# A hybrid convolution and attention block on one core: squares moved to GpSimd, a layernorm product kept in PSUM

## The chip, the cores and the metric

One core of one Trainium2 chip runs the whole program. The metric is the device time of one execution in microseconds, the median of several runs. TensorE (PE), VectorE (DVE), ScalarE (ACT), GpSimd (POOL) and SyncE (SP) each run their own queue of instructions in order; they meet at semaphores.

## The reference, cut to what matters

```python
def _ln_t(v, eps=1e-05):
    return (v - mean(v, -1)) / sqrt(var(v, -1) + eps)

x = x + nnmf_conv2d(relu(layernorm(x)), w_nnmf)    # 25 iterations of two 3x3 convolutions
xl = transpose(x)                                  # 8 images, 3136 tokens, 48 channels
h = layernorm_last(xl) * ln2_w + ln2_b             # layernorm "MLP"
xl = xl + gelu(h @ w1 + b1) @ w2 + b2              # 48 -> 192 -> 48
t = xl
q, k, v = split(_ln_t(t) @ Wqkv + bqkv)            # layernorm "ATTN", 6 heads of 8, no softmax
t = t + ((q @ k.T) * 8**-0.5 @ v) @ Wff + bff
y = q_acc(q_mul(_ln_t(t)) @ q_mul(W1).T) + ...     # layernorm "FFN", fp8 operands, fp16 sums
t = t + q_acc(q_mul(relu(y)) @ q_mul(W2).T) + ...
```

## The kernel before

The program has two parts. `nnmf` does the first layernorm and the 25 iterations, and ends at about 2,905 us. `layers`, which the change touches, does the rest.

`layers` takes the 8 images as 4 pairs. The two images of a pair stand side by side on the partitions (48 channels from partition 0, 48 from partition 64, `WIDE` = 112), and the 3136 tokens are cut into 8 chunks of 392 columns. Each chunk passes through stages, one stage a step: for pair a the stages `A_ADD` (0), `A_CENTRE`, `A_VAR`, `A_HIDDEN`, `A_OUT`, `A_VAR2`, `A_KV`, `A_VK` (7), and for the pair before it, b, the stages `B_APPLY` (0), `B_VAR`, `B_HIDDEN`, `B_OUT` (3). In step s, a stage with number n works on chunk s - n. A phase has 15 steps. The phases are (a = 0, no b), then three middle phases with both (a loop), then (no a, b = 3). So steps 6 to 9 of a middle phase have nearly every stage.

The order of work is written out by hand: each engine walks over the steps and does its stages in an order of its own. In a full step TensorE does: variance of FFN, `f2` of `B_OUT` (L1215), variance of MLP, apply (L1224), `f1` of `B_HIDDEN` (L1234), variance of ATTN, restore (L1243), centring (L1250), `vk` (L1257), `w2` (L1266), KV (L1277), `w1` (L1287). VectorE does: `r` (L1391), `t_attn` (L1396), `result` (L1402), normalisation of FFN into `quant`, copy of `t` (L1409), three `z` (L1415), the cast `act8` (L1421), normalisation of MLP into `normed_mlp`, `t` of `A_OUT` (L1428), two `keys_values` (L1438), normalisation of ATTN into `normed`. ScalarE does: `o` (L1124), a table load, Ln and Exp of FFN and the square of its estimate, `y` (L1134), the square of `t_attn`, Ln, Exp and square of MLP, the square of `t`, Ln, Exp and square of ATTN, a table load, three Gelu (L1151). GpSimd does: `scaled` of FFN, MLP and ATTN (L1068), `x_sum` (L1089), the square of the ATTN stream (L1073).

A layernorm is three things. A square of the centred stream goes through a matmul with ones, which leaves the sum of squares in a PSUM bank (L1198). Ln and Exp make of it an estimate `std0` of the reciprocal root. One Newton step corrects it: `newton` = (variance + eps) x `std0_sq` (L1366), then (1.5/KAPPA - `newton`) x `scaled` (L1372), where `scaled` is the stream times `std0`.

The PSUM banks are shared. Bank 0 is MLP's variance, bank 1 ATTN's, bank 2 FFN's; the KV matmuls write bank 2 with their first half and bank 0 with their second (`KV_BANKS = (2, 0)`). Five users take `OUT_BANK` in turn. Before TensorE writes a bank it waits for the last reader that `take` has noted down for it in this phase:

```python
def take(bank, done, count):
    if bank in reader:
        pe.wait_ge(*reader[bank])
    reader[bank] = (done, count)
```

Of the kernel before, what the change touches and what calls it, by code (L numbers as in the profile page):

```python
# [7 lines left out]
ACT = mybir.ActivationFunctionType  # L8
ALU = mybir.AluOpType
AX = mybir.AxisListType  # L10

IMAGES, CHANNELS, SIDE = 8, 48, 56
# [837 lines left out]
def layers(nc, x_dram, h_dram, out_dram, P):  # L850

    with ExitStack() as ctx:
# [14 lines left out]
        std0 = sb("std0", [WIDE, 3, 2, CHUNK])  # L867
        std0_sq = sb("std0_sq", [WIDE, 3, 2, CHUNK])
        scaled = sb("scaled", [WIDE, 3, 2, CHUNK])
        newton = sb("std_newton", [WIDE, 3, 2, CHUNK])  # L870
        normed_mlp = sb("normed_mlp", [WIDE, 2, CHUNK])
        normed = sb("normed", [WIDE, CHUNKS, CHUNK])
        quant = sb("quant", [WIDE, 2, CHUNK], FP8)
# [88 lines left out]
        with nc.Block() as block:  # L962
# [61 lines left out]
            @block.gpsimd  # L1024
            def _(pool):
                def fill(done, count, tile, value):

                    pool.memset(tile, value).then_inc(done, 1)
                    pool.wait_ge(done, count)


                fill(pool_fills, 1, h_in[32:SECOND], 0.0)

                fill(pair_sum, 1, pair_ones[:], 0.0)
                fill(pair_sum, 2, pair_ones[0:CHANNELS, 0:CHANNELS], 1.0)
                fill(pair_sum, 3, pair_ones[SECOND:WIDE, SECOND:WIDE], 1.0)
                fill(eye_ready, 1, eye[:], 0.0)
                pool.affine_select(out=eye[:], in_=eye[:], compare_op=ALU.not_equal, fill=1.0, base=0,
                                   pattern=[[-1, WIDE]], channel_multiplier=1).then_inc(eye_ready, 1)
                pool.wait_ge(eye_ready, 2)  # L1040
                fill(consts_ready, 1, consts[:, 0:1], EPS_LN)
                fill(consts_ready, 2, consts[:, 1:2], float(np.log(KAPPA)))

                fill(restoring_ready, 1, restoring[:], 0.0)
                for n, (first, width, row, along) in enumerate(((0, WIDE, 0, -1), (0, CHANNELS, WIDE, 0),
                                                                (SECOND, CHANNELS, WIDE + 1, 0))):
                    part = restoring[:, first:first + width]
                    pool.affine_select(out=part, in_=part, compare_op=ALU.not_equal, fill=1.0, base=-row,
                                       pattern=[[along, width]], channel_multiplier=1).then_inc(restoring_ready, 1)
                    pool.wait_ge(restoring_ready, n + 2)  # L1050
                for n, tile in enumerate(ZEROED[1]):
                    fill(pool_fills, n + 2, tile[:], 0.0)

                cells = head_mask[:].rearrange("p (h d) -> p h d", d=HEAD_DIM)
                fill(pool_fills, MASK_FILLED - 2, head_mask[:], HEAD_DIM ** -0.5)
                pool.affine_select(out=cells, in_=cells, compare_op=ALU.is_ge, fill=0.0, base=0,
                                   pattern=[[-HEAD_DIM, WIDE // HEAD_DIM], [0, HEAD_DIM]], channel_multiplier=1)\
                    .then_inc(pool_fills, 1)
                pool.wait_ge(pool_fills, MASK_FILLED - 1)
                pool.affine_select(out=cells, in_=cells, compare_op=ALU.is_ge, fill=0.0, base=HEAD_DIM - 1,  # L1060
                                   pattern=[[HEAD_DIM, WIDE // HEAD_DIM], [0, HEAD_DIM]], channel_multiplier=-1)\
                    .then_inc(pool_fills, 1)

                def layernorm(n, task, stream):

                    k, c, b = task
                    pool.wait_ge(LN[n]["std0"], c + 1)
                    pool.tensor_tensor(scaled[:, n, b], stream[0:WIDE, k], std0[:, n, b], ALU.mult).then_inc(LN[n]["scaled"], 1)  # L1068

                def squared(n, task, stream, ready):  # L1070
                    k, c, b = task
                    pool.wait_ge(ready, c + 1)
                    pool.tensor_tensor(square[:, n, b], stream[:, k], stream[:, k], ALU.mult).then_inc(LN[n]["square"], 1)  # L1073

                def phase(pair_a, pair_b):
                    for step in range(STEPS):
                        if task := chunk(step, B_VAR, pair_b):
                            layernorm(FFN, task, t_attn)
                        if task := chunk(step, A_VAR, pair_a):
                            layernorm(MLP, task, t)  # L1080
                        if task := chunk(step, A_VAR2, pair_a):
                            layernorm(ATTN, task, t)
                        if task := chunk(step, A_ADD, pair_a):
                            k, c, b = task
                            if k == 0:
                                pool.wait_ge(loaded, 64 * pair_a + 64)
                            if k >= 2:
                                pool.wait_ge(S["centred"], c - 1)
                            pool.tensor_tensor(by_block(x_sum[:, b]), x_in[:, :, k, :], by_block(h_in[:, k]), ALU.add)\  # L1089
                                .then_inc(S["x_added"], 1)  # L1090
                        if task := chunk(step, A_OUT, pair_a):
                            squared(ATTN, task, t, S["mlp_added"])

                phases(pool, phase)

            @block.scalar
            def _(act):
                act.wait_ge(consts_ready, 2)

                def squared(n, task, stream, ready):  # L1100
                    k, c, b = task
                    act.wait_ge(ready, c + 1)
                    act.activation(square[:, n, b], stream[:, k], ACT.Square).then_inc(LN[n]["square"], 1)

                def std(n, task):

                    k, c, b = task
                    act.wait_ge(LN[n]["var"], c + 1)
                    act.activation(std0[:, n, b], psum[0:WIDE, VAR_BANK + n, 0:CHUNK], ACT.Ln, scale=1.0 / CHANNELS,
                                   bias=consts[:, 0:1]).then_inc(LN[n]["log"], 1)  # L1110
                    act.wait_ge(LN[n]["log"], c + 1)
                    act.activation(std0[:, n, b], std0[:, n, b], ACT.Exp, scale=-0.5, bias=consts[:, 1:2])\
                        .then_inc(LN[n]["std0"], 1)
                    act.wait_ge(LN[n]["std0"], c + 1)
                    act.activation(std0_sq[:, n, b], std0[:, n, b], ACT.Square).then_inc(LN[n]["std0_sq"], 1)

                def phase(pair_a, pair_b):
                    log_exp_tables = False
                    for step in range(STEPS):
# [11 lines left out]
                        if task := chunk(step, B_HIDDEN, pair_b):  # L1131
# [1 line left out]
                            act.wait_ge(S["f_hidden"], c + 1)  # L1133
                            act.activation(y16[:, b], psum[0:2 * TILE, H_BANK:H_BANK + TILES, 0:CHUNK], ACT.Copy)\  # L1134
                                .then_inc(S["f_y16"], 1)
                        if task := chunk(step, B_APPLY, pair_b):
                            squared(FFN, task, t_attn, S["attn_added"])
                        if task := chunk(step, A_VAR, pair_a):
                            std(MLP, task)
                        if task := chunk(step, A_CENTRE, pair_a):  # L1140
                            squared(MLP, task, t, S["t_ready"])
                        if task := chunk(step, A_VAR2, pair_a):
                            std(ATTN, task)
                        if task := chunk(step, A_HIDDEN, pair_a):
# [12 lines left out]
            def _(pe):  # L1157
# [26 lines left out]
                def phase(pair_a, pair_b):  # L1184
# [8 lines left out]
                    def var(n, task):  # L1193

                        k, c, b = task
                        pe.wait_ge(LN[n]["square"], c + 1)
                        take(VAR_BANK + n, LN[n]["newton"], c + 1)
                        pe.matmul(psum[0:WIDE, VAR_BANK + n, 0:CHUNK], pair_ones[:], square[:, n, b], start=True, stop=True)\  # L1198
                            .then_inc(LN[n]["var"], 1)

# [99 lines left out]
            def _(dve):  # L1300
# [59 lines left out]
                def normalised(n, task, out):  # L1360

                    k, c, b = task
                    dve.wait_ge(LN[n]["std0_sq"], c + 1)
                    if k >= 2:
                        dve.wait_ge(LN[n]["normed"], c - 1)
                    dve.scalar_tensor_tensor(newton[:, n, b], psum[0:WIDE, VAR_BANK + n, 0:CHUNK], CHANNELS * EPS_LN,  # L1366
                                             std0_sq[:, n, b], ALU.add, ALU.mult).then_inc(LN[n]["newton"], 1)
                    if n == FFN:
                        dve.wait_ge(prepared, PREPARED)
                    dve.wait_ge(LN[n]["newton"], c + 1)  # L1370
                    dve.wait_ge(LN[n]["scaled"], c + 1)
                    dve.scalar_tensor_tensor(out, newton[:, n, b], 1.5 / KAPPA, scaled[:, n, b], ALU.subtract, ALU.mult,  # L1372
                                             reverse0=True, saturate=False if n == FFN else None).then_inc(LN[n]["normed"], 1)


# [113 lines left out]
```

## Time and profile before

| | |
|---|---|
| Median of 3 runs | 3467.68 us (3466.78 to 3469.49) |
| The profiled execution | 3468.55 us, span 3466.8 us |
| Mean granted clock of TensorE | 0.961 of full speed |
| Busy in the span: PE, DVE, ACT, POOL | 93%, 84%, 57%, 50% |
| The layers | from about 2930 us to the end of the span |

The profile lists busy time for each engine, the instructions in order of time with what ended the idle time before each, and a minimum, median and maximum for the instructions of one line. "TENSOR_TENSOR scaled<-t,std" reads the tiles `t` and `std0` and writes `scaled`; digits at the end of a name are left out. A wait is shown as "[us of idle <-engine, what it wrote, its line]".

### The profile page before, as it was taken

The page shows a single profiled execution, that of the slowest core. Times are in us where ns is not written, and L with a number is a line of the kernel's source. Part 1 is how long each engine was busy: PE and PEld are TensorE (multiplying, and loading weights), DVE is VectorE, ACT ScalarE, POOL GpSimd, SP SyncE. Part 2 cuts the span into 40 slices and gives each one's busy share as a digit, 9 for nine tenths or more (in the row PEclk, how much of TensorE's full clock was granted, in tenths as well). Part 3 has the DMA queues.
Part 4 walks back from the last instruction along what each step waited for, and adds up shares of the span by engine and source line. Part 5 has one row for each costly group of instructions (what it writes and reads, how often), then busy time and mean ns, then how long its engine had stood idle before and what let it go on. Part 6 is the DMA issues. An engine that isn't in the chain of part 4 may idle for free. (4 is left out here: it accounts for less than half of the span.)

```text
span 3466.8 us, 46686 instructions
## 1 busy us (share of the span) xinstructions
PE 3217.2 (93%) x16286; PEld 2638.8 (76%) x16286; DVE 2922.3 (84%) x3230; ACT 1966.2 (57%) x2430; POOL 1749.2 (50%) x810
## 2 busy tenths in 40 slices
PE   5748999999999999999999999999999994888886
PEld 3437888888888888888888888888888883544452
DVE  3956999999999999999999999999999996476663
ACT  3414555555555555555555555555555552797783
POOL 4644555555555555555555555555555553333330
PEclk8878999999999999999999999999999997999995
DMA  5000111111111111111111111111111114110200
GB/s 118 10 14 11 20 18 19 19 18 19 19 18 20 19 19 20 18 19 19 18 19 19 18 19 19 18 19 19 19 19 18 20 31 76 28 29 14 42 14 14
DMA packets 88109, 80.73 MB, mean 23 GB/s; under 512 B 43063, under 2 KB 86911, under 8 KB 86911
## 3 DMA queue, kind: packets, MB, share of 16 engines
q1 hardware_dynamic: 79806, 79.77, 14.8%
q10 hardware_dynamic: 8256, 0.38, 0.2%
q8 instruction: 25, 0.41, 0.0%
q14 instruction: 22, 0.17, 0.0%
HBM read 19.85 MB, written 14.49 MB: 10 GB/s over the span
## 5 line engine op out<-in xcount | busy, mean ns | idle before, releaser
L783 POOL TENSOR_TENSOR h_lo<-h,h_hi 120x1568 fp32r<-120x1568 f32 x192 | 635.3, 3309 | 1171.7 <-DVE group_sum L733 1143.0
L666 ACT ACTIVATE rinv<-banks,bias 96x784 f32<-96x784 f32 x384 | 350.7, 913 | 1113.0 <-PE banks L109 1095.4
L109 PE MATMUL banks<-ratio_hi,taps_hi 120*96 120x392 f32 x2412 | 844.4, 350 | 18.3 <-DVE ratio_lo L561 8.4
L109 PE MATMUL banks<-ratio_lo,taps_hi 120*96 120x392 f32 x2412 | 842.6, 349 | 0.0
L109 PE MATMUL banks<-ratio_hi,taps_lo 120*96 120x392 f32 x2412 | 840.4, 348 | 0.0
L109 PE MATMUL banks<-h_hi,taps_hi 120*96 120x392 f32 x2304 | 801.5, 348 | 22.9 <-POOL h_lo L783 13.1
L109 PE MATMUL banks<-h_hi,taps_lo 120*96 120x392 f32 x2304 | 800.5, 347 | 0.0
L109 PE MATMUL banks<-h_lo,taps_hi 120*96 120x392 f32 x2304 | 798.8, 347 | 0.0
L793 POOL TENSOR_TENSOR ratio_lo<-ratio,ratio_hi 120x1568 fp32r<-120x1568 f32 x192 | 633.7, 3300 | 0.6 <-ACT ratio_hi L702 0.6
L763 DVE TENSOR_TENSOR h<-h,snorm 96x1568 f32<-96x1568 f32 x192 | 568.2, 2959 | 0.1
L714 DVE SCALAR_TENSOR_TENSOR banks<-banks,rinv 96x784 f32<-96x784 f32 x384 | 374.4, 975 | 182.2 <-ACT rinv L669 182.2
L109 PEld LDWEIGHTS banks<-ratio_hi,taps_hi 120*96 120x96 f32 x2412 | 394.5, 164 | 92.6 <-issue 13.0
L109 PEld LDWEIGHTS banks<-ratio_lo,taps_hi 120*96 120x96 f32 x2412 | 394.3, 163 | 53.0
L109 PEld LDWEIGHTS banks<-ratio_hi,taps_lo 120*96 120x96 f32 x2412 | 395.6, 164 | 49.9 <-issue 0.5
L109 PEld LDWEIGHTS banks<-h_hi,taps_hi 120*96 120x96 f32 x2304 | 374.6, 163 | 73.6 <-issue 24.1
L109 PEld LDWEIGHTS banks<-h_lo,taps_hi 120*96 120x96 f32 x2304 | 375.0, 163 | 50.8
L109 PEld LDWEIGHTS banks<-h_hi,taps_lo 120*96 120x96 f32 x2304 | 375.5, 163 | 49.5
L717 DVE SCALAR_TENSOR_TENSOR banks<-banks,rinv 96x784 f32<-96x784 f32 x384 | 375.6, 978 | 13.2
L758 DVE TENSOR_TENSOR h<-banks,h 96x784 f32<-96x784 f32 x384 | 353.4, 958 | 4.6 <-PE banks L109 4.5
L752 DVE TENSOR_TENSOR ratio<-banks,xn 96x784 f32<-96x784 f32 x384 | 353.3, 959 | 0.0
L669 ACT ACTIVATE rinv<-rinv 96x784 f32<-96x784 f32 x384 | 330.1, 860 | 12.2
L680 ACT ACTIVATE h_hi<-h 120x1568 fp32r<-120x1568 f32 x192 | 288.0, 1500 | 7.0 <-PEq L184 7.0
(202 smaller groups left out, 3629.9 us busy)
## 6 DMA issues: line engine op xcount, KB each, us to landing
ratio<-ratio SPq DMA_DIRECT2D x400, 63.0 KB
h<-h SPq DMA_DIRECT2D x384, 63.0 KB
xn<-x_scratch SPq DMA_DIRECT2D x32, 147.0 KB
h_scratch<-h SPq DMA_DIRECT2D x64, 73.5 KB
x_in<-in_x SPq DMA_DIRECT2D x8, 588.0 KB, 9.5
h_in<-h_scratch SPq DMA_DIRECT2D x8, 588.0 KB, 13.1
out<-result SPq DMA_DIRECT2D x8, 588.0 KB, 6.4
x_scratch<-in_x SPq DMA_DIRECT2D x8, 294.0 KB, 6.2
```

The source lines that it names most:

```text
L109: last = pe.matmul(out, T[taps][:, kind, t, :], v[:, g * BLOCKS:(g + 1) * BLOCKS, at:at + SIDE], start=(n == 0), stop=(n == 3 * TAPS - 1))
L666: act.activation(half(rinv, k), bank_half(RECON, k), ACT.Ln, bias=bias[:, 1:2])\
L669: act.activation(half(rinv, k), half(rinv, k), ACT.Exp, scale=-1.0).then_inc(S["rinv_ready"], 1)
L680: act.activation(h_hi[:, n % 2, :, 1:1 + SIDE], rows_of(h[:, n]), ACT.Copy).then_inc(S["h_hi_ready"], 1)
L714: dve.scalar_tensor_tensor(bank_half(RECON, k), bank_half(RECON, k), EPS_NMF, half(rinv, k), ALU.add, ALU.mult).then_inc(S["product_ready" ...
L717: dve.scalar_tensor_tensor(bank_half(RECON, k), bank_half(RECON, k), 2.0, half(rinv, k), ALU.subtract, ALU.mult, reverse0=True).then_inc(S ...
L752: dve.tensor_tensor(half(ratio[0:CORE, n % 2], k), bank_half(RECON, k), half(xn[:, n], k), ALU.mult)\
L758: dve.tensor_tensor(half(h[0:CORE, n], k), bank_half(UPDATE, k), half(h[0:CORE, n], k), ALU.mult)\
L763: dve.tensor_tensor(h[0:CORE, n], h[0:CORE, n], snorm[:].unsqueeze(1).to_broadcast([CORE, GROUPS, BW]), ALU.mult).then_inc(S["h_ready"], 1)
L783: pool.tensor_tensor(h_lo[:, n % 2, :, 1:1 + SIDE], rows_of(h[:, n]), h_hi[:, n % 2, :, 1:1 + SIDE].bitcast(F32), ALU.subtract).then_inc(S ...
L793: pool.tensor_tensor(ratio_lo[:, n % 2, :, 1:1 + SIDE], rows_of(ratio[:, n % 2]), ratio_hi[:, n % 2, :, 1:1 + SIDE].bitcast(F32), ALU.subt ...
```

## The change

All squares in the layers go to GpSimd. `std0_sq` was ScalarE's third instruction of each layernorm and becomes GpSimd's first, ahead of `scaled`. The squares of the streams of FFN and MLP leave ScalarE too; on GpSimd they stand behind FFN's `scaled`, and behind ATTN's `scaled`. The tile `newton` goes away: VectorE writes the product of variance and squared estimate back into the variance's own PSUM bank, and its next instruction reads it from there. So that bank has its last reader one instruction later, and TensorE's `take` in `var` notes "normed" where it noted "newton".

```diff
-        newton = sb("std_newton", [WIDE, 3, 2, CHUNK])
...
                     pool.wait_ge(LN[n]["std0"], c + 1)
+                    pool.tensor_tensor(std0_sq[:, n, b], std0[:, n, b], std0[:, n, b], ALU.mult).then_inc(LN[n]["std0_sq"], 1)
                     pool.tensor_tensor(scaled[:, n, b], stream[0:WIDE, k], std0[:, n, b], ALU.mult).then_inc(LN[n]["scaled"], 1)
...
                         if task := chunk(step, B_VAR, pair_b):
                             layernorm(FFN, task, t_attn)
+                        if task := chunk(step, B_APPLY, pair_b):
+                            squared(FFN, task, t_attn, S["attn_added"])
                         if task := chunk(step, A_VAR, pair_a):
                             layernorm(MLP, task, t)
                         if task := chunk(step, A_VAR2, pair_a):
                             layernorm(ATTN, task, t)
+                        if task := chunk(step, A_CENTRE, pair_a):
+                            squared(MLP, task, t, S["t_ready"])
...
-                def squared(n, task, stream, ready):
-                    k, c, b = task
-                    act.wait_ge(ready, c + 1)
-                    act.activation(square[:, n, b], stream[:, k], ACT.Square).then_inc(LN[n]["square"], 1)
...
-                    act.wait_ge(LN[n]["std0"], c + 1)
-                    act.activation(std0_sq[:, n, b], std0[:, n, b], ACT.Square).then_inc(LN[n]["std0_sq"], 1)
...
-                        if task := chunk(step, B_APPLY, pair_b):
-                            squared(FFN, task, t_attn, S["attn_added"])
...
-                        if task := chunk(step, A_CENTRE, pair_a):
-                            squared(MLP, task, t, S["t_ready"])
...
-                        take(VAR_BANK + n, LN[n]["newton"], c + 1)
+                        take(VAR_BANK + n, LN[n]["normed"], c + 1)
...
+                    variance = psum[0:WIDE, VAR_BANK + n, 0:CHUNK]
...
-                    dve.scalar_tensor_tensor(newton[:, n, b], psum[0:WIDE, VAR_BANK + n, 0:CHUNK], CHANNELS * EPS_LN,
+                    dve.scalar_tensor_tensor(variance, variance, CHANNELS * EPS_LN,
                                              std0_sq[:, n, b], ALU.add, ALU.mult).then_inc(LN[n]["newton"], 1)
...
-                    dve.scalar_tensor_tensor(out, newton[:, n, b], 1.5 / KAPPA, scaled[:, n, b], ALU.subtract, ALU.mult,
+                    dve.scalar_tensor_tensor(out, variance, 1.5 / KAPPA, scaled[:, n, b], ALU.subtract, ALU.mult,
                                              reverse0=True, saturate=False if n == FFN else None).then_inc(LN[n]["normed"], 1)
```

## Rows read from the trace of the kernel before

**Rows 1.** The page's head: busy time, share and instructions of each engine.

```profile
PE 3217.2 (93%) x16286; PEld 2638.8 (76%) x16286; DVE 2922.3 (84%) x3230; ACT 1966.2 (57%) x2430; POOL 1749.2 (50%) x810
```

**Rows 2.** Busy time by phase: stretch, length, PE, PEld, DVE, ACT, POOL, clock, DMA.

```profile
3263.10:3382.30 119.20, 102.65 (x375) 57.05 (x375) 77.76 (x140) 95.10 (x145) 39.98 (x39) 0.96 0.04 10
3382.30:3458.30 76.00, 51.55 (x96) 18.25 (x96) 32.27 (x72) 31.16 (x49) 8.13 (x8) 0.56 0.00 0
```

**Rows 3.** The same columns for steps 5, 7 and 9 of the third middle phase.

```profile
3299.76:3311.41 11.65, 9.83 (x31) 4.67 (x30) 9.30 (x16) 11.40 (x19) 5.14 (x5) 1.00 0.00 0
...
3324.05:3336.66 12.61, 11.86 (x48) 7.08 (x48) 9.85 (x17) 11.66 (x18) 5.17 (x5) 1.00 0.00 0
...
3348.39:3357.81 9.42, 9.42 (x41) 5.96 (x39) 6.16 (x13) 9.14 (x14) 3.37 (x3) 1.00 0.00 0
```

**Rows 4.** Timeline of step 7: start us, us, engine, line, what, idle before.

```profile
3324.05 0.92 PE L1224 MATMUL banks<-normed,mix 112*114 112x392 f32 x2
...
3325.93 0.62 ACT L1112 ACTIVATE std<-std,consts 112x392 f32<-112x392 f32 x1
...
3326.63 1.02 POOL L1068 TENSOR_TENSOR scaled<-t_attn,std 112x392 f32<-112x392 f32 x1 [4.26 <-ACT std L1112]
...
3327.95 0.57 DVE L1372 SCALAR_TENSOR_TENSOR quant<-std_newton,scaled 112x392 fp8e5<-112x392 f32 x1
...
3328.46 0.57 DVE L1409 COPY t<-banks 114x392 f32<-114x392 f32 x1
...
3329.08 0.62 ACT L1112 ACTIVATE std<-std,consts 112x392 f32<-112x392 f32 x1
...
3329.17 2.20 PE L1266 MATMUL banks<-act,w 128*114 128x392 f32 x6
...
3329.78 1.03 POOL L1068 TENSOR_TENSOR scaled<-t,std 112x392 f32<-112x392 f32 x1 [2.13 <-ACT std L1112]
3329.82 1.63 DVE L1421 CAST act<-z 128x1176 fp8e5<-128x1176 f16 x1
...
3331.37 0.55 DVE L1366 SCALAR_TENSOR_TENSOR std_newton<-banks,std_sq 112x392 f32<-112x392 f32 x1
...
3331.96 1.37 DVE L1372 SCALAR_TENSOR_TENSOR normed_mlp<-std_newton,scaled 112x392 f32<-112x392 f32 x1
3331.97 0.63 PEld L1277 LDWEIGHTS banks<-w_kv,normed 112*98 112x98 f32 x4 [0.22 <-DVE std_newton L1366]
...
3332.86 1.34 POOL L1089 TENSOR_TENSOR x_sum<-x_in,h_in 112x392 f32<-112x392 f32 x1
```

**Rows 5.** One line each: count, duration ns minimum/median/maximum, first and last start.

```profile
L1372 DVE SCALAR_TENSOR_TENSOR normed_mlp<-std_newton,scaled x32: 566/1291/1387, 2939.1 to 3353.5; 112x392 f32<-112x392 f32 x32
...
L1366 DVE SCALAR_TENSOR_TENSOR std_newton<-banks,std_sq x96: 549/556/569, 2938.4 to 3445.6; 112x392 f32<-112x392 f32 x96
...
L1073 POOL TENSOR_TENSOR square<-t x32: 832/839/1162, 2960.0 to 3369.4; 114x392 f32<-114x392 f32 x32
...
L1115 ACT ACTIVATE std_sq<-std x96: 529/530/534, 2937.9 to 3444.5; 112x392 f32<-112x392 f32 x96
...
L739 DVE SCALAR_TENSOR_TENSOR banks<-banks,sinv x192: 557/560/571, 326.4 to 2903.5; 96x392 f32<-96x392 f32 x192
...
L744 DVE SCALAR_TENSOR_TENSOR snorm<-banks,sinv x192: 560/562/565, 327.0 to 2904.1; 96x392 f32<-96x392 f32 x192
```

**Rows 6.** Timeline of step 3: three `z` and the GpSimd instruction beside them.

```profile
3284.80 1.88 DVE L1415 TENSOR_SCALAR z<-y,cols 128x392 f16<-128x392 f16 x3
...
3285.30 1.03 POOL L1089 TENSOR_TENSOR x_sum<-x_in,h_in 112x392 f32<-112x392 f32 x1
```

**Rows 7.** Timeline of a step of the last phase: variance matmul and `f2`.

```profile
3421.14 1.62 PE L1198 MATMUL banks<-square,pair_ones 114*112 114x392 f32 x2 [1.22 <-DVE std_newton L1366]
...
3423.32 1.20 PE L1215 MATMUL banks<-act,f 128*112 128x392 fp8e5 x3 [0.57 <-issue]
```

## The prediction, made before the change was run

> **What bounds the kernel now.** I read the page's head first [rows 1]: TensorE is busy for 93% of the span, VectorE 84%, ScalarE 57%, GpSimd 50%. These are averages over two different programs. The change touches only the second, the layers, so the next view is the busy time by phase of the layers [rows 2]: five phases, of which the three in the middle (119 us each, one row stands for them) run two pairs of images at once; the other row is the last phase. There ScalarE is busy for 95.10 of 119.2 us and GpSimd for 39.98. That looks like an invitation to move work from the one to the other. Whether it pays is decided inside a step, so the third view is the same table for single steps of the third middle phase [rows 3]. In step 7, 3324.05 to 3336.66, TensorE is busy 11.86 of 12.61 us and ScalarE 11.66; VectorE 9.85; GpSimd 5.17. TensorE has 0.75 us to give back, so a relieved ScalarE can shorten this step by no more than that.
>
> The fourth view is the timeline of that step [rows 4]; I count from the apply matmul at 3324.05 (T0). What paces it is a round trip of TensorE and VectorE through OUT_BANK: apply, t_attn, restore, result, then **the normalisation of FFN**, then the copy of t at T0+4.41, then `w2` at T0+5.12. Later the second half of the KV matmuls sits at T0+7.92 with "0.22 <- DVE std_newton": it writes bank 0, the variance bank of the MLP layernorm, and starts as soon as the product of this step's MLP layernorm has been made. ScalarE is not what that waits for.
>
> **The change, part by part.**
>
> *ScalarE loses five squares a full step.* 5 x 0.53 = 2.65 us [rows 5], most of it after the first Exp. Its chain from `o` through the table load to the FFN Exp (ends T0+2.50) is untouched, since the table load waits for `o`. The MLP Exp, which ended at T0+5.65, moves up by two squares to about T0+4.8, and the ATTN Exp to T0+6.0. Cover: ScalarE then idles until `hidden`, so this gives nothing by itself.
>
> *GpSimd gains them.* A square takes 0.84 us there [rows 5], `scaled` 1.02 and `x_sum` 1.03 undisturbed [rows 4, 6]. A full step becomes 6 x 0.84 + 3 x 1.02 + 1.0 = 9.1 us: under the step's length, so not a bound by throughput. The order of its queue is what counts: each `std0_sq` now stands ahead of `scaled`, and FFN's stream square ahead of everything of MLP.
>
> *FFN.* std0 at T0+2.50; square 2.55 to 3.39; `scaled` to 4.37 (before: 3.6). Newton fits under it, the estimate `quant` starts at 4.48 where before it started at 3.9. So the copy of t and `w2` come 0.58 us late, in each step that has both.
>
> *The variance product in PSUM.* Newton with both ends in PSUM is an instruction that the other program already has, L739 at 560 ns, and the second step from PSUM is L744 at 562 [rows 5]: against 556 and 566 nothing changes. The Trainium skill, "Perfetto Trace Analysis", section Optimizing Scalar/DVE Operations, puts VectorE's access overhead at about 125 ns for PSUM and 60 ns for SBUF. By that the two instructions would be some 0.13 us longer a layernorm, an estimate from that page; L744 beside L1372 shows no such difference, and I go by the rows.
>
> What it gains: L1372 read two SBUF tiles and was stretched to a median of 1291 ns for `normed_mlp`, while L1366, with one SBUF input, never left 549 to 569 [rows 5]. With its first input in PSUM I take 566. What it costs: the bank is held for longer. `take` now waits for "normed", so the KV half at T0+7.92 waits for the whole MLP normalisation, which ended at T0+9.28 even before [rows 4].
>
> *Who holds up whom.* GpSimd and VectorE's all-SBUF instructions shut each other out. The cast took 1.63 us with `scaled` beginning 0.04 us before it, and `x_sum` 1.34 behind the `normed_mlp` that had waited [rows 4]; three `z` took 1.88, with an `x_sum` slipped in between two of them [rows 6]. So with both queues full they take turns, one instruction each. Before, GpSimd was nearly empty there. Now it is full. From T0+4.37: FFN stream square to 5.18; MLP square to 5.99; z1 (ready at 5.50) to 6.25; MLP `scaled` to 7.26; z2 to 7.52; ATTN square to 8.36; z3 to 8.62; ATTN `scaled` to 9.63; cast to 10.40; Newton to 10.95; `normed_mlp` to 11.55. The KV half follows at about 11.6 instead of 7.92: **+3.7 us**. The 0.58 of above lies under it. VectorE's remaining work (t, two `keys_values`, ATTN: 2.9 us) ends before the next T0.
>
> *Sum.* Steps 6, 7 and 8 of a middle phase have FFN, MLP and KV: 3.7 + 3.7 + 3.6 = 11.0. Step 9 has no FFN and its `z` is early: only the square ahead of `scaled` and the wait for "normed" count, 1.2. Step 5 has no KV: there the next variance matmul waits for `normed_mlp` at 11.55, so the next T0 is 12.3 instead of 11.65 [rows 3], and 0.2 more as VectorE then comes late to `r`: 0.9. Steps 2 to 4 lose in the same way and are shorter, so less is hidden; bounds 0.9 each and 2.6 each (three waits of 0.84); I take 5.0 for the three. The first step pays the stream square 0.31 dearer and a square ahead of `scaled`, less what the stretched L1372 gives back: 1.0. The end of the phase, a bare chain, 0.6: 0.84 more for the square, less Newton's overlap. Together 19.7, times three: **59 us**. The first phase has no FFN, `z` or cast: four steps at 0.3, its end 0.6, its start 0.5: 2.3. In the last phase the variance matmul, which waited for Newton at 3421.14, waits 0.65 longer, and would then end 0.1 us after `f2` wants TensorE [rows 7]: 7 x 0.13 and the start: 2. Sum 63 us. The profiled execution took 3468.55 us (span 3466.8); the median shown is 3467.68. I predict **3530 us**, 1.8% slower.
>
> Bounds. If `z` and cast keep GpSimd out as a group (one wait for all four), the cast ends at about 8.5 and the KV half starts at 9.8: 1.9 instead of 3.7 a step, and the shorter steps lose half: 63 becomes some 38, 3506. Upwards, turns that fall worse (one more GpSimd instruction of 1.0 in each of 21 steps) make it 84, 3552. The forecast's own range is 3506 to 3552.
>
> **The rivals.**
>
> *Turns matter less* (0.17): VectorE's group wins and ScalarE's lead is used in the short steps: 3480 to 3506. For it: before, no `z` met two GpSimd instructions in a row. Against it: [rows 6].
>
> *The clock falls* (0.08). The granted clock is 1.00 in all steps of [rows 3] and 0.56 in the last phase [rows 2], where TensorE has gaps in every step. Now each of nine steps has a gap of 3.7 us ahead of some 4.2 us of matmuls up to the next T0. At the lower of the levels 1.2 and 2.4 GHz these take twice as long: 9 x 4.2 = 38, 3568. Against it: dense work around each gap.
>
> *Faster, 3450* (0.10): ScalarE ends last. Its 2.65 us come off the steps up to what TensorE has idle: 1.8 in step 5, 0.75 in step 7, 0 in step 9 [rows 3], and about 1.4 in the others, 6 a phase, 18 in all. That decides if `normed_mlp` is out by T0+7.92, so that the KV half waits as little as before; it needs VectorE free of GpSimd up to there. For it: the stretched L1372 is cured, 0.72 us each. The Trainium skill, "SBUF — State Buffer", section Who interferes with whom, speaks for this cure: an instruction of VectorE with at most one SBUF input, outside the two-port modes, does not contend with GpSimd. By that rule the trace agrees on L1366. Against it: 11.55 is far from 7.92.
>
> *No change* (0.05): the waits land in idle time, ScalarE's gain pays the rest: 3465.
>
> **How the numbers follow.** Forecast 0.60, the four rivals 0.17, 0.08, 0.10, 0.05. This kernel's runs differ by 0.08%; 0.2%, 7 us, is about what can be told from no change. Slower: 0.60 + 0.17 + 0.08 = 0.85; same 0.05; faster 0.10. The range 3480 to 3560 leaves out faster, same and the slow clock's upper part: a little under 2 in 10 with the tails of the forecast inside.
>
> **What would show it.** `std_sq` at 0.84 on GpSimd and ScalarE some 80 us less busy over the layers; L1372 at 566 throughout; `z` and cast stretched to 1 us and more apiece; the KV half waiting for `normed_mlp` L1372 with gaps of 3 to 4 us in steps 6 to 8; middle phases of about 139 us, the first and the last about 2 us longer each. I am wrong if the middle phases are shorter than 122 us, if `z` is not stretched, or if TensorE waits for a stream square rather than for bank 0.

## The result, and the profile after

The changed kernel takes 3548.36 us (median of 4 runs, 3542.78 to 3550.49) against 3467.38 us for the kernel before on the same chip: ratio 1.023, 95% interval 1.0212 to 1.0248, slower by 81 us. The forecast was 3530 in a range of 3480 to 3560. The profiled execution took 3547.66 us, its span 3545.9.

The page's head of the kernel after, columns as in [rows 1]:

```profile
PE 3255.1 (92%) x16286; PEld 2646.7 (75%) x16286; DVE 2938.0 (83%) x3230; ACT 1888.9 (53%) x2270; POOL 1878.0 (53%) x970
```

ScalarE lost 160 instructions and 77 us, GpSimd gained 160 and 129 us. TensorE has the same 16286 matmuls and is busy for 38 us more: the first sign that the clock takes part. The same table by phase, the second and third middle phases and the last one, as [rows 2]:

```profile
3172.30:3315.60 143.30, 114.43 (x374) 62.28 (x374) 83.57 (x141) 75.61 (x105) 73.34 (x80) 0.88 0.15 25
3315.60:3458.70 143.10, 114.67 (x374) 62.34 (x374) 83.13 (x140) 75.61 (x105) 73.38 (x80) 0.88 0.04 8
3458.70:3537.00 78.30, 50.78 (x96) 17.95 (x96) 32.43 (x74) 22.09 (x32) 20.92 (x24) 0.58 0.00 0
```

A middle phase takes 24 us more than in [rows 2], three times 24 = 72. The first phase ends only 4.6 us later than before (3029.2 against 3024.6), but in this execution `nnmf`, which the change does not touch, was done 2.1 us earlier (last start of L744 at 2902.0, shown below, against 2904.1 in [rows 5]); the first phase itself is 6.7 us longer. The last is 2.2 longer: 81 in all. Of the 24 us, 12 are idle time of TensorE (28.9 against 16.5) and 12 are the same matmuls running slower (114.4 against 102.65), at a granted clock of 0.88 instead of 0.96.

Steps 5, 7 and 9 of the second middle phase, columns as in [rows 3]:

```profile
3216.26:3229.59 13.33, 11.23 (x32) 5.49 (x31) 9.49 (x16) 9.27 (x14) 9.34 (x10) 0.87 0.00 0
...
3244.86:3261.77 16.91, 13.72 (x48) 7.83 (x48) 10.63 (x17) 9.23 (x13) 9.35 (x10) 0.90 0.29 48
...
3278.40:3289.10 10.70, 9.80 (x41) 5.93 (x39) 6.27 (x13) 8.23 (x12) 4.73 (x5) 1.00 0.00 0
```

From one `o` to the next, steps 3 to 9 grew by 3.5, 2.2, 1.7, 2.6, 4.3, 5.1 and 1.1 us; the start up to the first `o` by 1.1 and the end by 2.4. GpSimd is busy for 9.34 us of a full step (forecast 9.1), less than any full step lasts. The timeline of step 7 after, to be read against [rows 4] (T0 is now 3244.86):

```profile
3244.86 0.92 PE L1217 MATMUL banks<-normed,mix 112*114 112x392 f32 x2
...
3247.44 0.84 POOL L1067 TENSOR_TENSOR std_sq<-std 112x392 f32<-112x392 f32 x1 [5.91 <-ACT std L1111]
...
3249.38 0.57 DVE L1366 SCALAR_TENSOR_TENSOR quant<-banks,scaled 112x392 fp8e5<-112x392 f32 x1 [0.50 <-POOL scaled L1068]
...
3249.86 0.56 DVE L1403 COPY t<-banks 114x392 f32<-114x392 f32 x1
3250.00 0.85 POOL L1067 TENSOR_TENSOR std_sq<-std 112x392 f32<-112x392 f32 x1
...
3250.34 2.43 DVE L1409 TENSOR_SCALAR z<-y,cols 128x392 f16<-128x392 f16 x3
...
3250.80 1.04 POOL L1068 TENSOR_TENSOR scaled<-t,std 112x392 f32<-112x392 f32 x1
...
3251.80 0.85 POOL L1067 TENSOR_TENSOR std_sq<-std 112x392 f32<-112x392 f32 x1
...
3252.62 1.02 POOL L1068 TENSOR_TENSOR scaled<-t,std 112x392 f32<-112x392 f32 x1
3252.87 1.40 DVE L1415 CAST act<-z 128x1176 fp8e5<-128x1176 f16 x1
...
3254.79 0.57 DVE L1366 SCALAR_TENSOR_TENSOR normed_mlp<-banks,scaled 112x392 f32<-112x392 f32 x1
...
3255.41 1.07 PE L1270 MATMUL banks<-w_kv,normed 112*98 112x224 f32 x4 [1.88 <-DVE normed_mlp L1366]
...
3256.27 3.80 PE L1280 MATMUL banks<-normed_mlp,w 112*128 112x392 f32 x6
```

`quant` starts at T0+4.52 (forecast 4.48) and the copy of t at T0+5.00 (4.99). The second KV half waits for `normed_mlp`, as forecast, but starts at T0+10.55 and not at 11.6: 2.6 us later than before, not 3.7. Then `w1` (L1280) takes 3.80 us at a granted clock of 0.56, the lower level, where it takes 2.14 at 1.00: 1.66 more. Together that is the 4.3 of the step.

How `z` and GpSimd take turns is seen in the single instructions. The first line has the three `z` of step 7 (count, ns minimum/median/maximum, first and last start), the others are from step 4:

```profile
L1409 DVE TENSOR_SCALAR z<-y,cols x3: 628/893/1069, 3250.3 to 3251.9; 128x392 f16<-128x392 f16 x3
...
L1409 DVE TENSOR_SCALAR z<-y,cols x3: 892/1071/1596, 3208.6 to 3211.0; 128x392 f16<-128x392 f16 x3
...
3208.31 0.84 POOL L1067 TENSOR_TENSOR std_sq<-std 112x392 f32<-112x392 f32 x1
3208.64 3.40 DVE L1409 TENSOR_SCALAR z<-y,cols 128x392 f16<-128x392 f16 x3
3208.86 3.67 PE L1259 MATMUL banks<-act,w 128*114 128x392 f32 x6 [1.04 <-DVE t L1403]
3209.11 1.01 POOL L1068 TENSOR_TENSOR scaled<-t,std 112x392 f32<-112x392 f32 x1
3210.08 0.85 POOL L1073 TENSOR_TENSOR square<-t 114x392 f32<-114x392 f32 x1
3210.89 1.03 POOL L1093 TENSOR_TENSOR x_sum<-x_in,h_in 112x392 f32<-112x392 f32 x1
```

In step 7 the turns go one to one: each `z` ends about 0.12 us after one of GpSimd's instructions (0.63 of the first beside the rest of a `std_sq`, 1.07 beside a `scaled`, 0.89 beside a `std_sq`). GpSimd hardly notices: its four instructions follow each other without a gap, at 0.85, 1.04, 0.85 and 1.02 us where 0.84 and 1.02 are undisturbed. In step 4 the turns fall worse: the first `z` takes 1.60 us, beside the rest of a `std_sq` and the whole of the `scaled` after it. By line, after (count, ns minimum/median/maximum, first and last start), against [rows 5]:

```profile
L1366 DVE SCALAR_TENSOR_TENSOR normed_mlp<-banks,scaled x32: 565/567/569, 2938.4 to 3427.7; 112x392 f32<-112x392 f32 x32
...
L1409 DVE TENSOR_SCALAR z<-y,cols x96: 311/618/1874, 3043.9 to 3532.1; 128x392 f16<-128x392 f16 x96
...
L1415 DVE CAST act<-z x32: 772/998/1400, 3044.8 to 3532.5; 128x1176 fp8e5<-128x1176 f16 x32
...
L744 DVE SCALAR_TENSOR_TENSOR snorm<-banks,sinv x192: 561/561/564, 325.2 to 2902.0; 96x392 f32<-96x392 f32 x192
```

`normed_mlp` is cured of its stretch, from a median of 1291 to 567; the stretch has moved to `z` (317 before) and the cast (774 before). The end of the phase, after, which answers to the bare chain of the forecast:

```profile
3303.50 1.15 PE L1191 MATMUL banks<-square,pair_ones 114*112 114x392 f32 x2 [1.89 <-DVE normed L1366]
3304.44 1.70 PE L1250 MATMUL banks<-keys_values 98*112 98x112 f32 x8
...
3305.93 2.41 PE L1270 MATMUL banks<-w_kv,normed 112*98 112x224 f32 x8
```

The variance matmul waits 1.89 us, 0.6 more than before, which is the forecast term. What was not in it is what follows: the three groups take 1.15, 1.70 and 2.41 us where before they took 0.88, 0.95 and 1.68.

### The profile page after: what moved, and what is told of

Same layout as the page of the kernel before. It is cut to its first block and busy times, and to the rows that moved or that the text cites. A ratio compares the mean times of both kernels' runs of the same rounds, so it can differ in the third digit from the quotient of the medians.

```text
span 3545.9 us, 46688 instructions
## 1 busy us (share of the span) xinstructions
PE 3255.1 (92%) x16286; PEld 2646.7 (75%) x16286; DVE 2938.0 (83%) x3230; ACT 1888.9 (53%) x2270; POOL 1878.0 (53%) x970
```

## The experiments

The ratios are to the kernel before on the same chip, which took 3468.6, 3469.2 and 3468.0 us beside the runs p, f and g; "costs" are differences from these. The times of steps are from one `o` to the next in one middle phase of the profile; in the other two a single step of p2, p3 and f1 differs by up to 1.7 us.

| Run | us | ratio (95%) | middle phases | steps 6, 7, 8, 9 |
|---|---|---|---|---|
| before | 3467.4 | | 118.9, 119.1, 119.3 | 12.65, 12.65, 11.72, 9.42 |
| after | 3548.4 | 1.023 (1.0212 to 1.0248) | 143.1, 143.3, 143.2 | 15.26, 16.97, 16.79, 10.56 |
| p1 | 3488.8 | 1.0055 (1.0038 to 1.0072) | 125.6, 124.0, 126.6 | 13.27, 13.25, 12.19, 9.77 |
| p2 | 3518.5 | 1.0144 (1.0127 to 1.0161) | 134.1, 136.2, 130.9 | 14.85, 14.05, 12.6, 9.51 |
| p3 | 3494.3 | 1.0074 (1.0058 to 1.0091) | 127.2, 127.9, 128.0 | 12.88, 12.89, 11.72, 9.42 |
| p4 | 3534.7 | 1.019 (1.0173 to 1.0207) | 139.2, 139.0, 137.3 | 15.24, 15.01, 13.83, 9.51 |
| f1 | 3543.8 | 1.0217 (1.02 to 1.0234) | 137.0, 141.5, 138.5 | 15.05, 13.63, 13.12, 9.89 |
| f2 | 3535.7 | 1.0201 (1.0184 to 1.0218) | 137.8, 138.5, 137.8 | 14.31, 14.32, 12.5, 10.39 |
| f3 | 3490.9 | 1.0064 (1.0047 to 1.0081) | 127.5, 127.0, 128.4 | 12.76, 12.75, 11.72, 9.45 |
| f4 | 3539.4 | 1.0204 (1.0187 to 1.0222) | 142.6, 138.3, 139.4 | 15.3, 15.27, 15.11, 10.99 |
| g1 | 3529.5 | 1.0176 (1.0159 to 1.0193) | 136.7, 136.3, 136.7 | 15.06, 13.61, 13.12, 9.89 |
| g2 | 3528.8 | 1.0176 (1.0159 to 1.0193) | 135.8, 136.5, 136.5 | 14.84, 14.33, 12.49, 10.39 |
| g3 | 3517.4 | 1.014 (1.0123 to 1.0157) | 132.9, 133.0, 133.1 | 13.15, 13.15, 12.49, 10.23 |
| g4 | 3488.4 | 1.0055 (1.0039 to 1.0072) | 124.0, 126.6, 122.6 | 12.55, 12.55, 11.72, 9.52 |

**p1, the product in PSUM alone; every square where it was before.**

```diff
-                        take(VAR_BANK + n, LN[n]["newton"], c + 1)
+                        take(VAR_BANK + n, LN[n]["normed"], c + 1)
...
-                    dve.scalar_tensor_tensor(newton[:, n, b], psum[0:WIDE, VAR_BANK + n, 0:CHUNK], CHANNELS * EPS_LN,
+                    dve.scalar_tensor_tensor(variance, variance, CHANNELS * EPS_LN,
```

> The product kept in PSUM alone, all squares on ScalarE as before. My theory (the bank that is held for longer costs TensorE, since the second KV half waits for bank 0): slower by 6 to 14 us, 3474 to 3482; normed_mlp at 567 ns in every instance; the KV matmuls wait for normed_mlp some 0.5 us in steps 6 to 9 of each middle phase (12 steps), the variance matmul of ATTN 0.6 us more at the end of four phases. Rival (VectorE's cured stretch of 0.7 us pays): 3450 to 3465, no wait for normed_mlp on TensorE.

It cost 20 us, more than the 6 to 14 expected. Steps 6 to 8 lose 0.6, 0.6 and 0.5, and the KV half waits for `normed_mlp` 0.46, 0.45 and 0.23 us in them, about as expected; step 9 loses 0.35 without such a wait. Steps 3 and 4 lose 0.9 and, in two phases of three, 2.1, which was not expected, and whose cause no run isolates. The stretched instruction is cured here too, and the kernel is no faster for it.

**p2, the squares of the estimates alone on GpSimd.**

```diff
                     pool.wait_ge(LN[n]["std0"], c + 1)
+                    pool.tensor_tensor(std0_sq[:, n, b], std0[:, n, b], std0[:, n, b], ALU.mult).then_inc(LN[n]["std0_sq"], 1)
```

> Only the squares of the estimates go to GpSimd; the streams' squares stay on ScalarE and the product in SBUF. My theory (std_sq ahead of scaled delays quant, the copy of t and w2 by 0.6 us in each full step, and GpSimd has three instructions more to take turns with z and cast): slower by 20 to 40 us, 3487 to 3507. Rival (GpSimd's lateness is hidden as long as bank 0 is released at the product): within 7 us of before.

50 us, more than expected and the largest part. The first phase is 4.3 us longer here, 2.7 in p1 and 0.2 in p3, of 6.7 after.

**p3, the squares of FFN's and MLP's streams alone on GpSimd.**

```diff
+                        if task := chunk(step, B_APPLY, pair_b):
+                            squared(FFN, task, t_attn, S["attn_added"])
...
+                        if task := chunk(step, A_CENTRE, pair_a):
+                            squared(MLP, task, t, S["t_ready"])
```

> Only the squares of the FFN and MLP streams go to GpSimd; estimates stay on ScalarE and the product in SBUF. My theory (the squares stand in GpSimd's queue next to VectorE's z, and the variance matmul of MLP waits for them): slower by 5 to 25 us, 3472 to 3492; the starts of the phases 0.3 us later. Rival (the streams' squares are a step early and ScalarE is relieved): faster by up to 10 us, 3457.

26 us, a little above the expectation; 0.24 each in steps 6 and 7 and, in one phase, 1.7 in step 8; the rest lies ahead of step 6: the first `o` of a phase comes 2.1 to 2.8 us later, and steps 3 to 5 lose 4 to 5.5.

**p4, p2 and p3 together; the product stays in SBUF.**

> All squares on GpSimd, the product in SBUF as before, so that bank 0 is released at the product. My theory (GpSimd's full queue between VectorE's z, cast and the MLP normalisation is most of the loss, the held bank a small part): 3530 to 3545, slower than before by 62 to 78 us; the KV matmuls wait for std_newton about 2 us in steps 6 to 8, and normed_mlp is stretched to 1.3 us again. Rival (the held bank is the main loss): 3480 to 3500.

66 us, as expected. The details were not: the KV half waits for `std_newton` 1.1 us in steps 7 and 8 alone, not 2 in steps 6 to 8, and `normed_mlp` has a median of 0.61 us, not 1.3. The parts (20, 50, 26) sum to 96 and together cost 81: waits overlap. With the squares there, keeping the product in PSUM adds 13.6 us (14.8 when each kernel is set against the one before on its own chip), most of it where the forecast had it: steps 7 and 8 go from 15.01 and 13.83 to 16.97 and 16.79, step 9 from 9.51 to 10.56. But step 6 stays as it is, the end of a phase is 2.1 longer, and the start up to the first `o` 1.3 to 2.4 shorter.

**f1, the changed kernel with `w1` ahead of KV in every step.** TensorE's hidden products need `normed_mlp` but not bank 0; moved ahead of KV, they fill its wait.

```diff
+                        if task := chunk(step, A_HIDDEN, pair_a):
+                            k, c, b = task
+                            pe.wait_ge(LN[MLP]["normed"], c + 1)
+                            for m in range(TILES):
+                                take(H_BANK + m, gelu[m], c + 1)
+                                pe.matmul(psum[0:2 * TILE, H_BANK + m, 0:CHUNK], w1[:, m, :], normed_mlp[:, b],
+                                          start=True, stop=True).then_inc(S["hidden"], 1)
```

> The changed kernel, with TensorE's w1 matmuls (L1280) put ahead of the KV matmuls in each step, so that they fill the time in which the second KV half waits for normed_mlp. My theory (the wait at bank 0, and the lower clock behind it, is most of what steps 6 to 9 lose): 3510 to 3530; no wait of the KV matmuls for normed_mlp over 0.3 us in steps 6 to 8, these steps at 13.3 to 14 us. Rival (GpSimd and VectorE set the step whatever TensorE does meanwhile): 3540 to 3555.

The total missed and lies in the rival's range. Steps 7 to 9 behave as the theory says (steps 6 to 9 of the first middle phase take 51.7 us instead of 59.6), but the first phase is 6.6 us longer than after and the phases' ends are 1.8 to 6.5 longer. Step 6 takes 15.05 us, except in the third middle phase, where it takes 13.62. `w2` of step 6, first in the second middle phase and then in the third:

```profile
3237.72 3.76 PE L1259 MATMUL banks<-act,w 128*114 128x392 f32 x6 [1.33 <-DVE t L1403]
...
3380.74 2.20 PE L1259 MATMUL banks<-act,w 128*114 128x392 f32 x6 [1.34 <-DVE t L1403]
```

The wait ahead of it is the same; the granted clock is 0.57 in the one and 1.00 in the other.

**f2, the changed kernel with the normalisation of MLP ahead of `z` and the cast on VectorE.**

```diff
+                        if task := chunk(step, A_VAR, pair_a):
+                            normalised(MLP, task, normed_mlp[:, task[2]])
                         if task := chunk(step, B_HIDDEN, pair_b):
```

> The changed kernel, with VectorE's normalisation of MLP put ahead of z and the cast. My theory (the normalisation is late because it stands behind z and cast, which take turns with GpSimd): the KV wait is gone, steps 6 to 8 at 13.3 to 14.3 us, 3505 to 3530. Rival (GpSimd's own chain up to scaled is what is late): the wait stays over 1.5 us, 3535 to 3550.

A miss by total, which lies at the lower edge of the rival's range, though the wait that the rival expected to stay is gone: steps 6 to 9 together are 8 us shorter, but the first `o` of a phase comes up to 4.8 us later (22.6 instead of 17.8 from the phase's start), since `f2` of `B_OUT` then waits for a later cast.

**f3, the same order in the kernel before.**

> Control: the same order of VectorE in the kernel before. There z and cast meet one GpSimd instruction at most, so I expect no gain worth the name: 3461 to 3475. Rival (the order is better for any kernel, since the stretched normed_mlp moves off the KV matmuls): 3440 to 3460.

Slower by 22 us, outside both ranges: the first `o` of a middle phase comes 3.7 to 5.1 us later and step 3 takes 1.4 to 2.4 more, while steps 6 to 9 hardly move (12.76, 12.75, 11.72, 9.45). The order is not a gain of its own: it won 13 us in the changed kernel and lost 22 in the kernel before.

**f4, the changed kernel with spare matmuls in TensorE's waits.** They write a bank of hidden products that is free and are read by nobody: four or two ahead of `w2`, eight ahead of the second KV half. They add work and leave out none.

```diff
+                    def spare(count):
+                        pe.wait_ge(*reader[H_BANK])
+                        for _ in range(count):
+                            pe.matmul(psum[0:WIDE, H_BANK, 0:WIDE], pair_ones[0:WIDE], eye[:], start=True, stop=True)
...
+                                spare(4 if step < A_VK else 2)
...
+                                    spare(8)
```

> The changed kernel, with spare matmuls on TensorE that compute nothing used: 4 (2 in the steps with vk) ahead of w2 in steps 4 to 8 and 8 ahead of the second KV half in steps 6 to 9 of a middle phase, in the time in which TensorE waits anyway. If the lower granted clock behind these waits costs 1.6 us in each of steps 6 to 8, as w2 at 3.8 us and w1 at 3.8 us suggest: 3528 to 3538, w2 and w1 at 2.2 us in all of them. If the clock costs nothing that the next wait doesn't take back: 3545 to 3555.

9 us faster than after (11 when each is set against the kernel before on its own chip), between the two. TensorE in step 7 of this run:

```profile
3251.14 1.73 PE L1197 MATMUL banks<-eye,pair_ones 112*112 112x112 f32 x16
...
3253.25 1.00 PE L1279 MATMUL banks<-w_kv,normed 112*98 112x224 f32 x4 [0.37 <-DVE normed_mlp L1375]
3254.09 2.14 PE L1289 MATMUL banks<-normed_mlp,w 112*128 112x392 f32 x6
```

The wait is filled, `w1` is back at 2.14 us, and the step is 15.27 instead of 16.97. A whole phase of this run, and its spare matmuls in that phase (the second row's columns: busy us, mean ns, idle before):

```profile
3308.80:3448.20 139.40, 116.16 (x470) 69.06 (x470) 83.58 (x140) 75.61 (x105) 73.36 (x80) 0.93 0.04 9
```

```profile
L1197 PE MATMUL banks<-eye,pair_ones 112*112 112x112 f32 x96 | 10.9, 262 | 0.0
```

Without the 10.9 the kernel's own matmuls take 105.3 us: of the 12 us by which they were slower in a phase some 9 are gone, and this phase is 3.8 shorter (the three are 0.5, 5.0 and 3.8 shorter, 3.1 on average; their ends scatter, and from the first `o` to the last they are 3.9 to 4.4 shorter). The rest had lain in time that TensorE would have waited anyway: in step 6 `w2` is back at 2.23 us, and the step still takes 15.3, as the KV half then waits the longer. So the clock cost some 3 to 4 us a phase on the path, an estimate from this one run, in which the spare matmuls can also hold something up (step 9 is 0.4 longer).

**g1, as f1, but in steps 6 to 9 of the middle phases alone.**

> The changed kernel, with TensorE's hidden products (line 1280 of after) issued ahead of the KV half, in steps 6 to 9 of the middle phases alone, where two pairs of heads are in flight. If the wait for bank 0 at the KV half is what steps 6 to 8 lose, and the loss of the earlier run with this order in all steps lay in the other steps: 8 us less in each of three middle phases, steps 6 to 8 at about 15.0 or less, 13.6 and 13.1 us, and 3518 to 3530 in all. Rival, that what is won there is given back at the phase's end or in the next phase's start: 3540 or more.

The upper edge of the expectation: 19 us of the change's 81 come back. Step 8 of this run, hidden products first:

```profile
3260.62 2.14 PE L1200 MATMUL banks<-normed_mlp,w 112*128 112x392 f32 x6
...
3262.60 0.92 PE L1282 MATMUL banks<-w_kv,normed 112*98 112x224 f32 x4
...
3263.91 1.00 PE L1282 MATMUL banks<-w_kv,normed 112*98 112x224 f32 x4 [0.39 <-DVE normed_mlp L1372]
```

The wait, 2.36 us in step 8 after, is 0.39; in step 7, 1.88 after, none is left. `w1` stays at 2.14. Steps 6 to 9 give 7.9 us a phase; 1.4 of them are given back at the phase's end.

Step 6 gains only 0.2 here, as in two phases of f1. There the late `normed_mlp` and the slow `w2` hide each other (after, the KV half waits only 0.2 us in step 6, behind a `w2` of 3.82): f4 cures the second alone (15.3 us), g1 the first alone (15.06), and only where both are gone, in the third middle phase of f1, are 1.6 us won (13.62).

**g2, as f2, but from step 4 of the middle phases on.**

```diff
+                        early = pair_b is not None and step >= A_OUT
+                        if early and (task := chunk(step, A_VAR, pair_a)):
+                            normalised(MLP, task, normed_mlp[:, task[2]])
```

> The changed kernel, with the MLP's normalisation on VectorE ahead of the three z and the cast, from step 4 of the middle phases on alone. If the wait at the KV half is for a normalisation that is merely late behind z and the cast: about 10 us less in each middle phase, steps 6 to 9 at 14.3, 14.3, 12.5 and 10.4, and 3510 to 3526 in all, since the start of a phase, which lost 4.8 us when the order was changed in all steps, keeps its order. Rival, that later z and casts cost as much at the next steps' output matmuls: 3535 or more.

3 us above the expected range, and far from the rival: 20 us come back, as in g1, by another way to the same end. All waits of TensorE's matmuls for `normed_mlp` ahead of KV in the middle phases, first the kernel after, then g2 (us, times, longest):

```profile
PE banks L1270 <- DVE normed_mlp L1366: 16.0, 12, 2.4
```

```profile
PE banks L1270 <- DVE normed_mlp L1366: 1.2, 3, 0.4
```

**g3, g2 with the three `z` on ScalarE.**

```diff
+                                relu = act.activation(z16[:, b, m], y16[:, b, m], ACT.Relu, bias=col(F_B1 + m, 2 * TILE))
...
-                                relu = dve.tensor_scalar(z16[:, b, m], y16[:, b, m], col(F_B1 + m, 2 * TILE), 0.0,
-                                                         ALU.add, ALU.max)
```

> The kernel of the run before this one (normalisation ahead from step 4), and the three z of each step computed on ScalarE (Relu with the bias, behind ATTN's root and ahead of gelu), so that no z stands beside GpSimd's squares. If z taking turns with GpSimd's squares on VectorE is what makes steps 3 to 5 and the first output of a step late: a further 5 to 8 us less in each middle phase, 3490 to 3510 in all, and the casts of VectorE alone at 1.1 to 1.4 us. Rival, that ScalarE, with three more passes a step, makes gelu late instead: no better than the run before, 3515 or more.

11 us better than g2, where 18 or more were expected: the total is in the rival's range, but the run is better than the one before it, which the rival denied. Step 3 goes from 12.48 to 10.6 and steps 6 and 7 to 13.15, so `z` on VectorE does cost there. Steps 4 and 5 stay at 13.3, with no `z` on VectorE. In step 4 of this run:

```profile
3198.82 0.57 DVE L1374 SCALAR_TENSOR_TENSOR quant<-banks,scaled 112x392 fp8e5<-112x392 f32 x1 [0.50 <-POOL scaled L1068]
...
3200.00 3.85 PE L1267 MATMUL banks<-act,w 128*114 128x392 f32 x6 [1.53 <-DVE t L1411]
...
3203.65 2.22 PE L1288 MATMUL banks<-normed_mlp,w 112*128 112x392 f32 x6
```

`quant` still stands behind a square and `scaled` on GpSimd, so the copy of t and `w2` are late, and `w2` then takes 3.85 us where it took 2.20 before. `w1` starts when `w2` ends. So in steps 4 and 5 it is not `z` on VectorE that holds the time; that it is FFN's square and the clock behind it is argued from this timeline. In f4, where `w2` is at 2.23 us, they take 12.78 and 12.44, so the clock is part of it; a run of g3 with spare matmuls, which would split the two, was not made.

**g4, the kernel before with the squares of MLP's and ATTN's estimates alone on GpSimd.**

```diff
+                    if n != FFN:
+                        pool.tensor_tensor(std0_sq[:, n, b], std0[:, n, b], std0[:, n, b], ALU.mult).then_inc(LN[n]["std0_sq"], 1)
```

> The kernel before, with the squares of the estimates of the MLP and of ATTN alone on GpSimd; those of the FFN's estimate and of the residual streams stay on ScalarE, and the product of variance and estimate stays in SBUF. If what the estimates cost on GpSimd lies in the FFN's chain (square, quant, t copy, w2) and in GpSimd's full queue beside z: 3460 to 3480. Rival, that any square of an estimate on GpSimd delays z by its turn wherever it stands: 3485 to 3505, two thirds of what all three estimates cost (50 us).

20 us slower: above what I expected, below the 33 us that the rival's two thirds give, and inside the rival's range of totals. FFN's estimate is then worth some 30 of p2's 50, by difference. Steps 5 to 7 are even 0.1 to 0.4 us shorter than before; step 3 loses 1.8 to 2.3, step 4 0.5 to 1.5, and two of the three phases' ends 3.3. Step 3 of this run:

```profile
3296.71 1.30 DVE L1375 SCALAR_TENSOR_TENSOR normed_mlp<-std_newton,scaled 112x392 f32<-112x392 f32 x1 [0.47 <-POOL scaled L1070]
...
3297.54 1.34 POOL L1070 TENSOR_TENSOR scaled<-t_attn,std 112x392 f32<-112x392 f32 x1
...
3297.93 1.07 DVE L1394 TENSOR_SCALAR r<-o,cols 112x392 f16<-112x392 f16 x1
3298.92 0.61 DVE L1399 SCALAR_TENSOR_TENSOR t_attn<-banks,mix_b,t 114x392 f32<-114x392 f32 x1
3299.59 0.91 PE L1246 MATMUL banks<-t_attn,restoring 114*112 114x392 f32 x2 [1.16 <-DVE t_attn L1399]
```

GpSimd runs one square late, and that reaches the next step: `normed_mlp` has waited for `scaled`, so VectorE comes late to `r`; the next `scaled` stands beside `r`, which takes 1.07 us instead of 0.32, and `t_attn` and restore follow. None of the runs beats the kernel before.

## Why the prediction was right, and where its steps were off

The direction, the range and the kind of cause held; the forecast of +63 us was 18 short of the median.

- **ScalarE gives nothing back.** Right: it is 77 us less busy (forecast 80) and no step of a middle phase is shorter. The condition of the rival "faster", `normed_mlp` out in time, was tested in p1: with `normed_mlp` cured and GpSimd no fuller than before, the KV half still starts later, and the kernel is slower.
- **FFN's square ahead of `scaled`.** Right in place and size (0.58 forecast, 0.6 measured at the copy of t) in step 7. That it lies under the wait for bank 0 holds there; in the steps without KV it does not, as step 4 of g3 shows.
- **The product in PSUM costs nothing in itself.** Nearly right: L1360 has a median of 565 ns, 9 more than before, and L1366 of 567. The Trainium skill, "Perfetto Trace Analysis", section Optimizing Scalar/DVE Operations, has VectorE's access to PSUM dearer than to SBUF (125 against 60 ns); this trace does not show that difference between these instructions. The Trainium skill, "SBUF — State Buffer", section Who interferes with whom, says that an instruction of VectorE with at most one SBUF input, outside the two-port modes, does not contend with GpSimd; the trace agrees for `normed_mlp`, 565 to 569 ns beside a GpSimd that is now full.
- **The wait for bank 0.** The mechanism is right (after, waits of 16.0 us; g1 and g2 take it away and win 19 and 20 us), its size was off: in step 7 the KV half was 2.6 us late, not 3.7. The turns went one to one there, as forecast. The term that failed is the 0.26 us by which each `z` was to hold GpSimd up: the `z` slipped in at next to no cost to it, the last `scaled` was done at T0+8.78 instead of 9.63, and cast and `normed_mlp` followed (T0+10.50 instead of 11.55). The one to one is no rule either: in step 4 a `z` waited for two.
- **The clock.** I set it aside as a rival at 0.08, because the work around each gap is dense. It falls nonetheless: 0.86 to 0.90 in steps 3 to 8, after TensorE had waited, against 1.00 in [rows 3]. But it does not cost what that rival said (12.7 us a phase) nor the 12 us by which the matmuls are slower; f4 won 3.1 us a phase by lifting it, 9 in the whole kernel. So in steps 6 to 8 a wait sized too high and a clock left out nearly cancelled: 11.0 us forecast, 12.0 measured, 8.7 in f4, where the clock is lifted. That the sum comes so near there is luck.
- **The other terms.** Steps up to 4: 6.8 against 6.0; step 5: 1.7 against 0.9; step 9: 1.1 against 1.2; the end of a phase: 2.4 against 0.6, of which the wait is 0.6 and slower matmuls the rest; the first phase: 6.7 against 2.3, in which the same matmuls are busy for 81.0 us instead of 77.0; the last phase 2.2 against 2. Most of what the sum lacks lies in stretches with a lower clock; how much of it in the ends and in the first phase is the clock alone no run here tells.
- **I said I would be wrong if TensorE waited for a stream square rather than for bank 0.** In the middle phases its matmuls waited 16.0 us for `normed_mlp` ahead of KV, where before there was no such wait, and 8.8 for stream squares on GpSimd, where before they waited 5.8 for them on ScalarE. So bank 0 is the larger, but the squares cost too: 26 us alone in p3, mostly in the early steps. Nor is bank 0 all of it: `w2` waited 17.1 us for the copy of t (8.7 before), `f2` 11.0 (4.5 before), and of the 37 us by which TensorE's waits grew over the three phases bank 0 has 16.

## What to carry to other kernels

An engine with little to do is no free place: write out the order of its queue and what it holds up beside it (here VectorE's `z` and cast) before moving work to it, and look at the shorter steps, where nothing hides a late instruction. A tile that is written back into a bank moves the bank's last reader; look up who writes that bank next. When the same matmuls are busy for longer, look at the granted clock; where it has fallen, only a run that lifts it shows how much of that was on the path. And a delay that is hidden behind another shows nothing when it is cured alone: step 6 gained only where both were gone.

## What the runs showed of the hardware that was not expected

- With both queues full the turns are uneven: each of the three `z` in step 7 waited for one GpSimd instruction (2.43 us in all), in step 4 the first waited for two (3.40 us), and GpSimd's instructions beside them were at most 0.02 us longer than undisturbed.
- Small matmuls in TensorE's waits, 10.9 us of them a phase, raised the granted clock of a phase from 0.88 to 0.93, and the kernel was faster with more work in it.
- Like `z`, `r` can be stretched though it reads a single SBUF tile: 0.32 us alone, it took 1.07 us beside a `scaled` of 1.34.
